# Operands of the next phase loaded into buffers that the last tile has freed, at three changes of phase

## The chip, the cores and the metric

The kernel runs on one core of one Trainium2 chip. The metric is the time of one execution in microseconds (us). 2980.24 is the median of three runs (2979.38 to 2980.86).

## The reference, cut to what matters

A batch of 1024 rows goes through two encoders, an attention over four states per row, an output projection, an "interference" of the four states, and a small network on top.

```python
def enc(W1, b1, g, be, W2, b2):                      # two encoders, er and ei; x is (1024, 2048)
    h = gelu(_ln(x @ W1.T + b1, g, be))               # HID = 2048
    return (h @ W2.T + b2).reshape(Bsz, N, D)         # N = 4 states of D = 512
sr, si = enc(er...), enc(ei...)
qr, kr, vr = (heads(sr @ W.T + b) for W in (Wq_r, Wk_r, Wv_r))     # 8 heads of 64
qi, ki, vi = (heads(si @ W.T + b) for W in (Wq_i, Wk_i, Wv_i))
ar = qr kr + qi ki;  ai = qi kr - qr ki               # 4 x 4 scores per head and row
w = softmax(sqrt(ar ** 2 + ai ** 2 + 1e-08) * HD ** (-0.5))
attn_r, attn_i = (w vr) @ Wo_r.T + bo_r, (w vi) @ Wo_i.T + bo_i
R = attn_r int_Wr - attn_i int_Wi;  I = attn_r int_Wi + attn_i int_Wr
f = cos(phase between the states) * strength;  sup = sum of f * (R, I), normalised
amp = |sup meas|;  z = gelu(_ln(amp @ post_W.T + post_b))
y = relu(relu([z, x] @ W_top1 + b_top1) @ W_top2 + b_top2) @ W_top3
```

## The kernel before, in words

The program is four blocks that follow one another: `encoders_phase`, `attention_phase`, `output_projection_phase`, `interference_and_top_phase`. A block ends when every engine has come to its end; each engine then passes a barrier (the wait for `barrier_Pool_Activation_PE_DVE_SP_release` in the order listings) and branches to its part of the next block. The buffers in SBUF belong to a block, so they are given back and taken anew at each change. Every fp32 operand of TensorE is split in a high and a low part (fp32r), and each product is three matmuls (`PARTS`): high by high, high by low, low by high.

**Encoders.** 68 output tiles of 128 features by 1024 rows, each the sum over 16 slices of the input, so 96 matmuls of 512 columns (L242). The moving operand lies whole in SBUF (`mov_hi`, `mov_lo`, 64 KB per partition each). The weights come in four pieces per tile through `w_stage` (SyncE, L136); GpSimd splits a piece (L218, L221) as soon as TensorE has used the piece before it in that place (`piece_used`). ScalarE evicts each tile (L292) and stores it to `u_scratch` (L295). During the last seven pairs of tiles three idle engines also split weights that later blocks need ("later" jobs): SyncE loads one (L193), ScalarE rounds it (L371), VectorE takes the remainder (L496), ScalarE stores both parts to `later_scratch` (L376). There are 21 jobs, three to a pair. The matrices of the attention (`in_qkv`) are not among them. At the end ScalarE waits for all these stores and for those of the tiles.

**Attention.** Eight tiles of 128 rows. SyncE loads the states `sr`, `si` of a tile (L608, four slices each), VectorE splits them (L846, L852: the cast and the remainder). Tile 0 also needs the six matrices: SyncE loads each (L620, 1 MB), ScalarE rounds it (L756), VectorE takes the remainder (`low_mat`, L835). TensorE then makes 16 bank fills for q and k and 8 for v, 12 matmuls each (L662), the scores (L686) and the weighted sums (L699); the first two fills of tile t+1 are put before and after the sums of tile t. SyncE stores the result by head (`store_o`, L625) and at the end waits for these stores.

**Output projection.** Eight tiles, 96 matmuls each (L1145), over the loaded and split result (L1077, L1102, L1104) and the two `wo` matrices, whose parts come from `later_scratch` (`load_later_matrix`, L1014, 512 KB a transfer). ScalarE and VectorE write both parts of the outcome (L1163, L1119), ScalarE stores it (L1168) and at the end waits for the stores. GpSimd meanwhile loads and splits interference weights.

**Interference and top.** 16 units of 96 matmuls (L1502) over four chunks of `a_parts` that SyncE loads from `attn_scratch` (L1394), then the measurement and top layers.

## Time and profile before

| | |
|---|---|
| time, median of three runs | 2980.24 us |
| the profiled execution: its time, and its span in the profile | 2982.07 us, 2980.3 us |
| TensorE matmuls, busy | 2851.1 us (96%), 14416 |
| VectorE, ScalarE, GpSimd busy | 1169.8, 932.8, 904.2 us |
| mean granted TensorE clock | 0.979 of full speed |
| moved by DMA | 394.79 MB, mean 132 GB/s |

Busy time of an engine is the sum over its instructions; matmuls overlap, so each reads 0.39 us while one starts every 0.23 us. A clock of 0.50 is 1.2 GHz, 1.00 is 2.4 GHz. In a timeline row the first number is the start in us from the span's start, the second the time that the row covers, and the brackets hold the idle time of that engine before the row and what ended it.

### The profile page before, as it was taken

Reading aid. Unit: us, or ns where it says so; the run is one execution under the profiler, and the core shown is the slowest. Engines: PE = TensorE matmul, PEld = TensorE weight load, DVE = VectorE, ACT = ScalarE, POOL = GpSimd, SP = SyncE. Lnnn points to the kernel's source line nnn. Section 1 sums busy time; section 2 is a strip of 40 time slices with the busy share of each in tenths; the row PEclk is TensorE's granted clock in tenths of the full one; section 3 lists DMA queues with packets and bytes.
Section 4 is the critical chain, followed back from the end, with each engine's and each line's share of the span. In section 5 each row is a group of like instructions: output and inputs, shape, how many; then the busy total and the mean of one; then the engine's idle time right before and its main releaser. Section 6 shows DMA issues by size and latency. Waiting matters only on the chain. (4 is left out here: it accounts for less than half of the span.)

```text
span 2980.3 us, 37877 instructions
## 1 busy us (share of the span) xinstructions
PE 2851.1 (96%) x14416; PEld 2324.1 (78%) x14416; DVE 1169.8 (39%) x1206; ACT 932.8 (31%) x1260; POOL 904.2 (30%) x634
## 2 busy tenths in 40 slices
PE   8999999999999999999959999999979989899897
PEld 6888887788888888888848888888868868678775
DVE  4232356543323203000033232233336529787835
ACT  2000011100221202011125656566523225565722
POOL 5555546575445545444441000000004100100000
PEclk9999999999999999999979999999989999999998
DMA  5222215422444525445450111111059855756311
GB/s 188 71 74 70 77 65 173 171 92 71 130 150 164 183 70 187 157 150 201 172 198 30 35 49 56 56 56 56 29 174 335 277 213 196 264 208 222 117 47 64
DMA packets 156110, 394.79 MB, mean 132 GB/s; under 512 B 15761, under 2 KB 53649, under 8 KB 140306
## 3 DMA queue, kind: packets, MB, share of 16 engines
q1 hardware_dynamic: 128994, 272.26, 28.6%
q10 hardware_dynamic: 22576, 109.06, 9.2%
q0 software_dynamic: 4480, 12.65, 1.3%
q8 instruction: 39, 0.64, 0.1%
q14 instruction: 21, 0.17, 0.0%
HBM read 264.94 MB, written 128.98 MB: 132 GB/s over the span
## 5 line engine op out<-in xcount | busy, mean ns | idle before, releaser
L242 PE MATMUL ps<-mov_hi,w_hi 128*128 128x512 f32 x2176 | 674.9, 391 | 18.1 <-DVE mov_lo L401 12.3
L242 PE MATMUL ps<-mov_hi,w_lo 128*128 128x512 f32 x2176 | 671.5, 390 | 0.0
L242 PE MATMUL ps<-mov_lo,w_hi 128*128 128x512 f32 x2176 | 671.3, 390 | 0.0
L218 POOL TENSOR_TENSOR w_hi<-w_stage,zeros 128x512 fp32r<-128x512 f32 x272 | 383.1, 1408 | 663.1 <-PE ps L242 504.0
L242 PEld LDWEIGHTS ps<-mov_hi,w_hi 128*128 128x128 f32 x2176 | 408.9, 188 | 107.9 <-issue 13.0
L242 PEld LDWEIGHTS ps<-mov_lo,w_hi 128*128 128x128 f32 x2176 | 409.6, 188 | 85.5
L242 PEld LDWEIGHTS ps<-mov_hi,w_lo 128*128 128x128 f32 x2176 | 409.3, 188 | 85.3
L221 POOL TENSOR_TENSOR w_lo<-w_stage,w_hi 128x512 fp32r<-128x512 f32 x272 | 426.3, 1567 | 21.3
L292 ACT ACTIVATE out_sb<-ps,bias_cols 128x1024 f32<-128x1024 f32 x68 | 76.0, 1118 | 1055.3 <-PE ps L242 1055.3
L1502 PE MATMUL ri_banks<-int_hi,a_parts 128*128 128x512 f32 x1024 | 329.1, 401 | 22.1 <-DMA a_parts<-attn_scratch 16.8
L1502 PEld LDWEIGHTS ri_banks<-int_hi,a_parts 128*128 128x128 f32 x1024 | 195.2, 191 | 73.4 <-DMA a_parts<-attn_scratch 19.5
L1502 PE MATMUL ri_banks<-int_lo,a_parts 128*128 128x512 f32 x512 | 204.8, 400 | 0.0
L771 ACT ACTIVATE k_both<-banks,qk_bias 64x512 f32<-64x512 f32 x256 | 175.1, 684 | 78.9 <-PE banks L662 76.2
L972 POOL DMA_DIRECT2D int_stage<-in_int_w x8 | 5.5, 693 | 636.4 <-DVE o_lo L1104 634.6
L415 DVE TENSOR_TENSOR dev<-out_sb,shift 128x1024 f32<-128x1024 f32 x30 | 40.7, 1358 | 397.2 <-ACT out_sb L292 397.2
L860 DVE TENSOR_TENSOR masked<-ps_x,same_row 128x256 f32<-128x256 f32 x64 | 27.2, 425 | 353.8 <-PE ps_x L686 353.8
L496 DVE TENSOR_TENSOR later<-load_sb,later 128x1024 fp32r<-128x1024 f32 x21 | 25.1, 1224 | 308.8 <-ACT later L371 308.8
L401 DVE TENSOR_TENSOR mov_lo<-load_sb,mov_hi 128x1024 fp32r<-128x1024 f32 x48 | 75.9, 1604 | 169.4 <-ACT mov_hi L327 168.9
L662 PE MATMUL banks<-sr_hi,qkv_hi 128*128 128x512 f32 x256 | 104.3, 407 | 32.8 <-DVE qkv_lo L835 28.1
L1145 PE MATMUL wo_banks<-o_hi,wo_hi 128*128 128x512 f32 x256 | 101.0, 394 | 17.7 <-DMA wo_lo<-later_scratch 17.7
L1502 PEld LDWEIGHTS ri_banks<-int_lo,a_parts 128*128 128x128 f32 x512 | 97.8, 191 | 23.2
L459 DVE TENSOR_TENSOR load_sb<-load_sb,mean_bc 128x1024 f32<-128x1024 f32 x32 | 49.2, 1539 | 143.3 <-DMA load_sb<-u_scratch 143.3
(206 smaller groups left out, 3950.6 us busy)
## 6 DMA issues: line engine op xcount, KB each, us to landing
w_stage<-in_w_enc SPq DMA_DIRECT2D x272, 256.0 KB, 2.8
a_parts<-attn_scratch SPq DMA_DIRECT2D x64, 1024.0 KB, 4.9
u_scratch<-out_sb ACTq DMA_DIRECT2D x68, 512.0 KB, 2.6
attn_scratch<-attn_sb ACTq DMA_DIRECT2D x32, 1024.0 KB, 7.6
later_scratch<-later ACTq DMA_DIRECT2D x21, 1024.0 KB, 7.2
load_sb<-u_scratch SPq DMA_DIRECT2D x32, 512.0 KB, 5.2
h_scratch<-load_sb ACTq DMA_DIRECT2D x32, 512.0 KB, 5.0
load_sb<-h_scratch SPq DMA_DIRECT2D x32, 512.0 KB, 4.8
```

The source lines that it names most:

```text
L218: pool.tensor_tensor(w[0][:, q, :], w_stage[:, q, :], zeros[:], ALU.add) \
L221: pool.tensor_tensor(w[1][:, q, :], w_stage[:, q, :], w[0][:, q, :].bitcast(F32), ALU.subtract).then_inc(w_split, 1)
L242: last = pe.matmul(ps[:, j, half * HALF:(half + 1) * HALF], w[wp][:, q, kk * P:(kk + 1) * P], mov[mp][:, k, half * HALF:(half + 1) * HALF] ...
L292: act.activation(out_sb[:, j, :], ps[:, j, :], ACT.Identity, bias=bias[:, bass.ds(tile, 1)]).then_inc(tile_out, 1)
L401: dve.tensor_tensor(mov[1][:, k, :], load_sb[:, k % PLACES, :], mov[0][:, k, :].bitcast(F32), ALU.subtract) \
L415: dve.tensor_tensor(dev[:], out_sb[:, j, :], shift[:], ALU.subtract).then_inc(centred, 1)
L459: dve.tensor_tensor(load_sb[:, j, :], load_sb[:, j, :], mean_bc[:], ALU.subtract) \
L662: last = pe.matmul(banks[:, x % BANKS, :], lhs, rhs, start=n == 0, stop=n == len(products) - 1)
L771: return act.activation(dst.rearrange("p g x -> p (g x)"), banks[src, (4 * et + m) % BANKS, :], ACT.Identity, scale=scale, bias=qk_bias[sr ...
L860: dve.tensor_tensor(masked[:].rearrange("p g m b -> p (g m) b"), ps_scores.rearrange("p (x b) -> p x b", b=GR), same_row[:].unsqueeze(1).b ...
L1145: last = pe.matmul(banks[:, DK * c + et, :], wts[wp][:, c, k, et * P:(et + 1) * P], o[op][:, c, k, :], start=n == 0, stop=n == 3 * DK - 1)
L1502: last = pe.matmul(banks[:, j, n, :, :].rearrange("p c e -> p (c e)"), a[:, x, ap, k, n * P:(n + 1) * P], int_w.parts[wp][:, n, KH * kh + ...
```

## The change

The blocks stay, and so does the barrier between them. What changes:

- **Buffers and semaphores across blocks.** The encoders' buffers are laid out anew so that the attention's buffers fall on parts that free up early (`AttentionBuffers`: state staging over `load_sb`, `sr` parts over the "later" buffers, the six matrices over the two `mov` buffers). The same is done for the two following blocks (`ProjectionBuffers`, `FinishBuffers`). Semaphores of transfers that cross a block's end live in `Links`.
- **Split beforehand.** The six attention matrices become twelve more "later" jobs (33 in all), six to a pair over five pairs and three in the sixth; they are loaded back as parts, 2 MB each in place of 1 MB, and L756 and L835 go away.
- **Encoders to attention.** SyncE loads `sr` and three of the four slices of `si`, and then each matrix as the piece of the last tile that read its place is used (`FREED_BY`). VectorE splits `sr` in the encoders' block. The last `si` slice, which needs the last tile's store, is loaded after the barrier.
- **Attention to projection.** When the last tile's q and k fills are done, SyncE loads `o` of tile 0 and both `wo` matrices, before it issues the last tile's stores; VectorE splits half of `o` in the attention's block.
- **Projection to interference.** SyncE loads the four `a_parts` chunks of tile 0 after the last `o` has been split, two of them after the first half of the last tile's matmuls.
- **Waits for stores.** They move from the end of a block to the start of the next, on the engines that need them; TensorE has none.

SyncE (the DMA queue of L136, L193, L608 and L620), end of the encoders' block and start of the attention's, before:

```order
L193 DMA load_sb<-in_later 128x1024
L197 REGISTER_ALU
L197 COMPARE_AND_BRANCH
L49 UNCONDITIONAL_BRANCH
L599 UNCONDITIONAL_BRANCH [waits barrier_Pool_Activation_PE_DVE_SP_release]
L601 ISA
L602 DMA qk_bias<-in_qk_bias 128x16
L603 DMA v_bias<-in_v_bias 128x8
L604 DMA ids<-in_ids 128x32
L608 DMA sr_stage<-u_scratch 128x4x128 x4
L620 DMA k_both<-in_qkv 128x2048 x2
L608 DMA si_stage<-u_scratch 128x4x128 x4
```

and in the changed kernel (L124 is `load_s`, L1127 is `load_later_matrix`; `qkv` is the buffer of the matrices' parts):

```order
L124 DMA sr_stage<-u_scratch 128x4x128 x3
L295 DMA w_stage<-in_w_enc 128x512 [waits w_split] x4
L124 DMA si_stage<-u_scratch 128x4x128 [waits u_stored1,u_stored0]
L124 DMA si_stage<-u_scratch 128x4x128 x2
L1127 DMA qkv<-later_scratch 128x1024 [waits piece_used]
L1127 DMA qkv<-later_scratch 128x1024 x3
L1127 DMA qkv<-later_scratch 128x1024 [waits piece_used]
L1127 DMA qkv<-later_scratch 128x1024 x3
...
L206 UNCONDITIONAL_BRANCH
L742 UNCONDITIONAL_BRANCH [waits barrier_Pool_Activation_PE_DVE_SP_release]
L124 DMA si_stage<-u_scratch 128x4x128 [waits s_i_loaded,u_stored1,u_stored0]
```

All state and matrix loads but one slice now stand ahead of the barrier, and the slice stands behind all 24 matrix transfers.

SyncE, end of the attention's block, before (its last branch waits for the stores of `o`):

```order
L625 DMA o_scratch<-o_sb 128x512 [waits o_out] x8
L522 UNCONDITIONAL_BRANCH [waits o_stored2,o_stored3,o_stored1,o_stored0]
L1068 UNCONDITIONAL_BRANCH [waits barrier_Pool_Activation_PE_DVE_SP_release]
L1070 DMA wo_bias<-in_wo_bias 128x8
L1077 DMA o_stage<-o_scratch 64x4x512 x2
L1014 DMA wo_hi<-later_scratch 128x1024
```

and in the changed kernel (L161 is `load_o`, L755 `store_o`):

```order
L161 DMA o_stage<-o_scratch 64x4x512 [waits o_stored3,o_stored2,bank_full,o_stored1,o_stored0]
L161 DMA o_stage<-o_scratch 64x4x512
L1127 DMA wo<-later_scratch 128x1024 x4
L161 DMA o_stage<-o_scratch 64x4x512 x2
L1127 DMA wo<-later_scratch 128x1024 x4
L755 DMA o_scratch<-o_sb 128x512 [waits o_out] x8
L695 UNCONDITIONAL_BRANCH
L1226 UNCONDITIONAL_BRANCH [waits barrier_Pool_Activation_PE_DVE_SP_release]
L1229 UNCONDITIONAL_BRANCH [waits o_stored2,o_stored3,o_stored1,o_stored0]
```

The loads of the projection's first operands have moved ahead of the last tile's eight stores, and the wait for the stores behind the barrier.

The diff, cut to its core (line numbers left out; the new classes hold the buffers named above):

```diff
+SPLIT_PLACES = 3
+SPLIT_PER_PAIR = 2 * SPLIT_PLACES
...
-LATER_INT, LATER_MR, LATER_MI, LATER_POST, LATER_TOP1, LATER_TOP2, LATER_WO, SPLITS = 0, 8, 10, 12, 14, 16, 17, 21
...
+(LATER_QKV, LATER_INT, LATER_MR, LATER_MI, LATER_POST, LATER_TOP1, LATER_TOP2, LATER_WO,
+ SPLITS) = 0, 12, 20, 22, 24, 26, 28, 29, 33
...
+    PLACE = (4, 5, 2, 3, 0, 1)
+    FREED_BY = (0, 1, 2, 3, 0, 1)
...
+    def load_mat(self, eng, scr, m):
+        load_later_matrix(eng, scr["later"], LATER_QKV + 2 * m, [self.part(x, m) for x in range(2)],
+                          self.links.mat_loaded[m])
...
-            with sp.Fori(EI2 + 1, END) as i:
-                weights(2 * i)
-                for c in range(2):
-                    load_later(i, c)
-                weights(2 * i + 1)
-                for c in range(2, SPLIT_PER_PAIR):
-                    load_later(i, c)
+            with sp.Fori(EI2 + 1, END - 2) as i:
+                for j in range(2):
+                    weights(2 * i + j)
+                    for c in range(SPLIT_PLACES):
+                        load_later(i, SPLIT_PLACES * j + c)
+            weights(2 * (END - 2))
+            for c in range(SPLIT_PLACES):
+                load_later(END - 2, c)
+            weights(2 * (END - 2) + 1)
+            weights(2 * (END - 1))
+            sp.wait_ge(later_split, SPLIT_PLACES + SPLITS)
+            sp.wait_ge(load_used[3], filled_before(2, KT - 1) + 1)
+            att.load_s(sp, scr, 0, 0)
+            weights(2 * (END - 1) + 1)
+            sp.wait_ge(stored[0], 16 * (ALL_TILES // 2))
+            sp.wait_ge(stored[1], 16 * (ALL_TILES // 2 - 1))
+            att.load_s(sp, scr, 0, 1, ks=range(DK - 1))
+            for m in range(6):
+                sp.wait_ge(piece_used, PIECES * (ALL_TILES - 1) + att.FREED_BY[m] + 1)
+                att.load_mat(sp, scr, m)
...
+            with act.Fori(EI2 + 1, END - 2) as i:
+                for j in range(2):
+                    out(j, 2 * i + j, i, summed=False)
+                    later_jobs(i, range(SPLIT_PLACES * j, SPLIT_PLACES * (j + 1)))
+            out(0, 2 * (END - 2), END - 2, summed=False)
+            later_jobs(END - 2, range(SPLIT_PLACES))
+            out(1, 2 * (END - 2) + 1, END - 2, summed=False)
             for j in range(2):
-                act.wait_ge(stored[j], 16 * (ALL_TILES // 2))
                 act.wait_ge(gelu_stored[j], 16 * KT)
+            for j in range(2):
+                out(j, 2 * (END - 1) + j, END - 1, summed=False)
...
+            for c in range(SPLIT_PLACES):
+                dve.wait_ge(later_stored[c], 16 * (SPLITS // SPLIT_PLACES + 1))
+            dve.wait_ge(links.s_loaded[0], 16 * DK)
+            att.split_s(dve, 0, 0)
...
         @block.sync
         def _(sp):
+            for j in range(2):
+                sp.wait_ge(links.u_stored[j], 16 * (ALL_TILES // 2))
+            sp.wait_ge(s_loaded[1], 16 * (DK - 1))
+            att.load_s(sp, scr, 0, 1, ks=range(DK - 1, DK))
...
-            for m in range(6):
-                if m == 0:
-                    load_s(0, 0)
-                if m == 2:
-                    load_s(0, 1)
-                if m >= 4:
-                    sp.wait_ge(mat_split, m - 1)
-                sp.dma_start(mat_stage[m], t["qkv"][m]).then_inc(mat_loaded[m % 4], 16)
...
             with sp.Fori(0, ROW_TILES - 1) as tile:
                 for c in range(2):
                     sp.wait_ge(s_split, 2 * tile + c + 1)
-                    load_s(tile + 1, c)
+                    att.load_s(sp, scr, tile + 1, c)
                 store_o(tile)
+            for j in range(OUTS):
+                sp.wait_ge(o_stored[j], 16 * (HEADS // OUTS + 1))
+            sp.wait_ge(bank_full, FILLS * ROW_TILES + 4 * DK)
+            for c in range(2):
+                proj.load_o(sp, scr, 0, c)
+                proj.load_wo(sp, scr, c)
             store_o(ROW_TILES - 1)
-            for j in range(OUTS):
-                sp.wait_ge(o_stored[j], 16 * (HEADS // OUTS * ROW_TILES + 1))
...
-                pe.wait_ge(mat_split, m + 1)
+                pe.wait_ge(mat_loaded[m], 64)
...
-            for m in range(6):
-                act.wait_ge(mat_loaded[m % 4], 16 * (m // 4 + 1))
-                act.activation(mat_hi[m], mat_stage[m], ACT.Copy).then_inc(mat_rounded, 1)
...
-            def low_mat(m):
-                dve.wait_ge(mat_rounded, m + 1)
-                dve.tensor_tensor(mat_lo[m], mat_stage[m], mat_hi[m].bitcast(F32),
-                                  ALU.subtract).then_inc(mat_split, 1)
...
+                else:
+                    proj.split_o(dve, 0, 0)
...
-            split_s(0, 0)
-            for m in range(2):
-                low_mat(m)
-            split_s(0, 1)
-            for m in range(2, 6):
-                low_mat(m)
+            dve.wait_ge(s_loaded[1], 16 * (DK - 1))
+            att.split_s(dve, 0, 1, range(DK - 1))
+            dve.wait_ge(s_loaded[1], 16 * DK)
+            att.split_s(dve, 0, 1, range(DK - 1, DK))
...
+        def wait_attention_stored(eng):
+            for j in range(links.O_PLACES):
+                eng.wait_ge(links.o_stored[j], 16 * (HEADS // links.O_PLACES * ROW_TILES + 1))
...
-            for c in range(2):
-                load(0, c, first=True)
-                load_later_matrix(sp, scr["later"], LATER_WO + 2 * c, [w[:, c, :, :] for w in wts], wo_loaded[c])
+            wait_attention_stored(sp)
             with sp.Fori(1, ROW_TILES) as tile:
                 for c in range(2):
-                    load(tile, c)
+                    sp.wait_ge(o_split, 2 * (tile - 1) + c + 1)
+                    proj.load_o(sp, scr, tile, c)
+            for kh in range(2):
+                sp.wait_ge(attn_stored[kh], 16 * 3)
+            sp.wait_ge(o_split, 2 * ROW_TILES)
+            for x in range(2):
+                finish.load_chunk(sp, scr, 0, x)
+            sp.wait_ge(bank_full, FILLS * ROW_TILES + DK)
+            for x in range(2, 4):
+                finish.load_chunk(sp, scr, 0, x)
...
-            for c in range(2):
-                split_o(0, c)
-            dve.wait_ge(bias_loaded, 16)
+            split_o(0, 1)
+            wait_attention_stored(dve)
...
-            for j in range(SLOTS):
-                act.wait_ge(attn_stored[j], 16 * (2 * ROW_TILES + 1))
...
+        def wait_projection_stored(eng):
+            for j in range(2):
+                eng.wait_ge(links.attn_stored[j], 16 * (2 * ROW_TILES + 1))
...
-            load_a(0, 0, first=True)
+            wait_projection_stored(sp)
```

## Rows read from the trace of the kernel before

**Rows 1.** The page, part 1: busy time, share of the span, instructions.

```profile
PE 2851.1 (96%) x14416; PEld 2324.1 (78%) x14416; DVE 1169.8 (39%) x1206; ACT 932.8 (31%) x1260; POOL 904.2 (30%) x634
```

**Rows 2.** Who waited for whom, TensorE: us in total, times, longest us.

```profile
PE banks L662 <- DVE qkv_lo L835: 30.0, 2, 28.1
PE wo_banks L1145 <- DMA wo_lo<-later_scratch: 17.7, 1, 17.7
PE ri_banks L1502 <- DMA a_parts<-attn_scratch: 16.8, 7, 10.9
...
PE ri_banks L1502 <- issue: 5.3, 1, 5.3
...
PE banks L662 <- ACT q_cat L771: 4.7, 1, 4.7
```

**Rows 3.** Timeline of TensorE at the three changes, and one short gap.

```profile
502.94 0.73 PE L242 MATMUL ps<-mov_hi,w_hi 128*128 128x512 f32 x2 [1.57 <-POOL w_lo L221]
...
1540.32 0.77 PE L662 MATMUL banks<-sr_hi,qkv_hi 128*128 128x512 f32 x1 [28.10 <-DVE qkv_lo L835]
...
1549.52 0.49 PE L662 MATMUL banks<-si_hi,qkv_hi 128*128 128x512 f32 x1 [1.92 <-DVE qkv_lo L835]
...
1570.06 0.65 PE L686 MATMUL ps_x<-k_both,q_cat 128*32 128x64 f32 x32
...
2213.53 0.79 PE L1145 MATMUL wo_banks<-o_hi,wo_hi 128*128 128x512 f32 x1 [17.73 <-DMA wo_lo<-later_scratch]
...
2401.65 0.80 PE L1502 MATMUL ri_banks<-int_hi,a_parts 128*128 128x512 f32 x1 [10.93 <-DMA a_parts<-attn_scratch]
```

**Rows 4.** Windows: us, busy of each engine, granted clock, DMA share, GB/s.

```profile
500.00:506.00 6.00, 4.43 (x20) 3.35 (x19) 3.31 (x2) 1.11 (x1) 5.58 (x4) 1.00 0.65 219
...
1550.00:1551.00 1.00, 1.00 (x6) 0.77 (x5) 1.00 (x1) 0.00 (x0) 0.69 (x2) 0.77 0.76 131
1553.00:1554.00 1.00, 1.00 (x4) 0.71 (x3) 0.00 (x0) 0.00 (x0) 0.81 (x1) 0.52 0.93 346
2199.00:2200.00 1.00, 0.00 (x0) 0.00 (x0) 0.00 (x0) 0.00 (x0) 0.00 (x0) 0.54 0.01 2
2219.00:2220.00 1.00, 1.00 (x5) 0.81 (x4) 0.97 (x2) 0.69 (x1) 0.00 (x0) 0.72 1.02 406
...
2407.00:2408.00 1.00, 1.00 (x5) 0.83 (x4) 0.00 (x0) 0.00 (x0) 0.00 (x0) 0.85 1.03 434
```

**Rows 5.** Ends of blocks: last issues, a last store's landing, SyncE's first issue.

```profile
2195.66 1.35 SPq L625 DMA_DIRECT2D o_scratch<-o_sb  x2
...
2392.45 0.34 ACTq L1168 DMA_DIRECT2D attn_scratch<-attn_sb  x1
...
DMA to landing us min/median/max: 3.9/3.9/3.9
...
2396.86 2.04 SPq L1394 DMA_DIRECT2D a_parts<-attn_scratch  x4
```

**Rows 6.** DMA: a transfer of a part of `wo`, and two windows.

```profile
wo_lo<-later_scratch SPq DMA_DIRECT2D x4, 512.0 KB, 13.3
...
1533.00:1536.00 3.00, 0.00 (x0) 0.00 (x0) 3.00 (x8) 0.02 (x1) 2.39 (x3) 0.50 1.04 417
...
1528.00:1546.00 18.00, 5.68 (x18) 4.64 (x19) 11.54 (x17) 4.79 (x3) 14.65 (x12) 0.56 1.05 343
```

**Rows 7.** Groups of instructions, 1512 to 1545 us: the split of four state slices.

```profile
L852 DVE TENSOR_TENSOR sr_lo<-sr_stage,sr_hi 128x512 fp32r<-128x512 f32 x4 | 2.5, 686 | 0.0
...
L846 DVE CAST sr_hi<-sr_stage 128x512 fp32r<-128x512 f32 x4 | 1.5, 437 | 5.4 <-DMA sr_stage<-u_scratch 5.4
```

**Rows 8.** End of the encoders: half a weight split, two "later" remainders, `w_stage` landings.

```profile
1491.92 1.30 POOL L221 TENSOR_TENSOR w_lo<-w_stage,w_hi 128x512 fp32r<-128x512 f32 x1
...
1493.56 2.36 DVE L496 TENSOR_TENSOR later<-load_sb,later 128x1024 fp32r<-128x1024 f32 x2 [20.62 <-ACT later L371]
...
DMA to landing us min/median/max: 2.6/2.8/8.1
```

More of the change, by code:

```diff
@@ new lines, with __init__, sem @@
+SETS = 4
+GROUPS = 16
+GR = P // GROUPS
+TOKENS = 4 * GR
+SUBS = GROUPS // SETS
+NB = N * P
+ROW_TILES = B // P
+DK = D // P
+KH = DK // 2
+EH = D // 2
+class Links:
+    O_PLACES = 4
+    def __init__(self, ctx, nc):
+        def sem(name):
+            return ctx.enter_context(nc.semaphore(name))
+        self.mat_loaded = [sem(f"mat_loaded{m}") for m in range(6)]
+        self.s_loaded = [sem(f"s_{c}_loaded") for c in "ri"]
+        self.s_rounded = sem("s_rounded")
+        self.s_split = sem("s_split")
+        self.u_stored = [sem(f"u_stored{j}") for j in range(2)]
+        self.o_stored = [sem(f"o_stored{j}") for j in range(self.O_PLACES)]
+        self.wo_loaded = [sem(f"wo_loaded{c}") for c in range(2)]
+        self.o_loaded = [sem(f"o_loaded{c}") for c in range(2)]
+        self.o_rounded = sem("o_rounded")
+        self.o_split = sem("o_split")
+        self.attn_stored = [sem(f"attn_stored{j}") for j in range(2)]
+        self.a_loaded = [sem(f"a_loaded{x}") for x in range(4)]
@@ L53, in encoders_phase @@
+def encoders_phase(nc, t, scr, att_ctx, att_consts, links):
+    with ExitStack() as ctx:
         sems = []
@@ L91, in encoders_phase @@
         tile_out = sem("tile_out")
-        stored = [sem(f"stored{j}") for j in range(2)]
+        stored = links.u_stored
         centred = sem("centred")
@@ L188, in _ @@
             fill(2, EI2)
+            att_consts.load(sp, t)
             def load_later(i, c):
@@ L581, in attention_phase @@
         o_out = sem("o_out")
-        o_stored = [sem(f"o_stored{j}") for j in range(OUTS)]
         block = ctx.enter_context(nc.Block())
@@ L1044, in sem, with output_projection_phase @@
+def output_projection_phase(nc, t, scr, int_w, consts, links, proj, finish):
+    with ExitStack() as ctx:
         def sem(name):
@@ L1259, in interference_and_top_phase @@
         banks = ctx.enter_context(nc.psum_tensor("ri_banks", [P, 2, N, 2, EH], F32))
-        a_loaded = [sem(f"a_loaded{x}") for x in range(CHUNKS)]
+        a_loaded = links.a_loaded
         chunk_used = sem("chunk_used")
```

457 lines of the change are left out of this document (240 added, 217 removed).

## The prediction, made before the changed kernel was run

> **What bounds the kernel now.** I read the page first: TensorE is busy in 96% of the span, every other engine in 40% or less [rows 1]. So only what TensorE waits for, or does at the low clock, can change the time. Next the waits of TensorE: its three longest stand one at each change of phase, 28.1, 17.7 and 10.9 us [rows 2]. The timeline places them: the gaps end at 1540.32, 2213.53 and 2401.65, so they begin at 1512.2, 2195.8 and 2390.7 [rows 3]. I call these three moments, the end of a phase's last matmul, T1, T2 and T3. Last, the windows show the second cost of a gap: the granted clock falls to 0.50 about 3 us into it (54% of 2199 to 2200, that is 3.3 us after T2) and comes back only after the work has restarted [rows 4].
>
> **What each change costs today.** The measure is the delay of the following work against a TensorE that never stopped.
>
> Between T2's restart and T3 lie 768 matmuls in 177.2 us [rows 3]. Their first part ran at 1.2 GHz until about 2219.6 [rows 4], 6.1 us, half of it lost. (177.2 - 3.0) / 768 = 0.227 us is the pitch at full clock.
>
> - T1: from the first fill to the first score are six fills of 12 matmuls, 72 x 0.227 = 16.3 us. The first score starts at 1570.06 [rows 3]. Lost: 1570.1 - 1512.2 - 16.3 = **41.5 us**. In it are the gap of 28.1, gaps of 1.9 and 4.7 (the latter for ScalarE, which still has matrices to round) [rows 2, 3], and half clock.
> - T2: 17.7 + 3.0 = **20.7 us**.
> - T3: 10.9, and half clock until about 2407.3 [rows 3, 4], 5.7 us, half lost, 2.8: **13.7 us**.
>
> Together 75.9 us. Everything behind a change hangs on TensorE's progress, so I take the end to move by what is saved.
>
> **T1 in the changed kernel.** The work hidden: 12 more "later" jobs and the split of `sr` run on ScalarE and VectorE beside the last tiles; that cover I examine below. The new path: matrices 0, 1 and 2 are issued during the last tile, after its first, second and third quarter (5.4 us each), and are in or nearly in at T1. Matrices 3, 4 and 5 are issued at T1, in the code's order, although the places of 4 and 5 were free much earlier. They are 12 transfers of 512 KB [rows 6]. SyncE issues four in 2.04 us [rows 5], so 12 take 6.1 us, and only then does it reach the barrier. The barrier costs 0.5 us: the last projection store is issued at 2392.45 and lands 3.9 later, at 2396.35, and SyncE issues the next block's load at 2396.86 [rows 5]. TensorE starts at about T1 + 6.7, at half clock, and makes the two fills of q and k of `sr` by about T1 + 14. Then it needs `si` whole. Its last slice is queued behind the 12 transfers: 12 x 0.524 MB, plus 0.26 MB of the slice, plus 0.52 MB of the last tile's own store make 7.1 MB. The rate is bounded by the two windows, 417 GB/s (large rows) and 343 GB/s (with strided states and GpSimd's gathers) [rows 6]: 17.0 to 20.7 us, after a lead of about 2.0 (the fastest `w_stage` landing, 2.6, less 256 KB at 417 GB/s, 0.6) [rows 6, 8]. Landing at T1 + 19.1 to 22.8; I take the middle, 20.9, as the queue holds both kinds. Its cast and remainder take 0.44 + 0.69 us [rows 7], with 0.1 between: the third fill starts at T1 + 22.1 (20.3 to 24.0). To the first score are then four fills, 48 x 0.227 = 10.9, and half clock for 3.4 us (after the short gap of 1.92, from 1550.2 to about 1553.6 [rows 3, 4]) to 6.1, costing 1.7 to 3.0; I take 2.3. Lost: 22.1 + 10.9 + 2.3 - 16.3 = **19.0 us** (16.6 to 21.6).
>
> The trace reached 417 GB/s from HBM [rows 6]. The Trainium skill, "DMA: Bandwidth & Descriptors", section "Specifications", puts one core's HBM limit near 358 GB/s; by that the 7.1 MB would take an estimated 19.8 us, and the loss would be 0.9 us more than my sum. I go by the trace.
>
> **T2.** The 6.3 MB of `o` and `wo` are issued when the last q/k fill is done, at least the eight v fills (96 x 0.227 = 21.8 us) and the weighted sums before T2, against 18 us of transfer at the low rate; both waits of the first projection matmul are then met before T2. VectorE's split of half of `o`, as many elements as four state slices, takes the place of their 4.0 us [rows 7], which the other tiles have there. What is left is the barrier: SyncE issues the last `o` store until 2197.0 [rows 5], plus 0.5: TensorE restarts at T2 + 1.7. Whether the clock falls is open: it did after a gap of 1.92 us and did not after 1.57 (1.00 in that window) [rows 3, 4]. I take the fall, nearer by row, 1.7 us: **3.4 us** (1.7 to 4.7).
>
> **T3.** Two chunks are issued when the last `o` is split, two after half of the last tile, 48 x 0.227 = 10.9 us before T3; 2.1 MB at 343 GB/s are 6.1 us and the lead 2.0, so they land within the tile. The last arrival at the barrier is ScalarE, whose last store is issued until 2392.8 [rows 5], plus 0.5: T3 + 2.6. Half clock for 3.4 to 5.7 us costs 1.7 to 2.8, say 2.2: **4.8 us** (2.6 if the clock holds, to 5.4).
>
> **Sum.** 19.0 + 3.4 + 4.8 = 27.2 us remain of 75.9, so 48.7 us are saved (44.2 to 55.0). The profiled execution took 2982.07 us, giving 2933.4; it stood 1.8 above the median 2980.24. Against the median: **2931.5 us**.
>
> **The cover in the encoders.** Between T1 - 300 us and T1 - 50 us each tile (21.8 us) now carries 1.0 MB of weights, three loads of 0.5, three stores of 1.0 and 0.5 of output, 6.3 MB. SyncE is in order: a "later" load waits for the split of the job three before it, which ends 4.3 us into the next tile (1493.56 + 1.2, with the tile begun at 1490.4 [rows 8]); so the next tile's four weight pieces are issued about 6.8 us into a tile, behind three loads. Had they the worst landing seen, 8.1 us, and 4 more for the loads ahead, the first would land at 19; its split takes two instructions of 1.30 us, 2.7 in all [rows 8], ready at 21.7, just as TensorE wants it; later pieces have 5.4 us each. I cost this at nothing: at 417 GB/s all of a tile's bytes are done by then, and the worst landing already had competing stores.
>
> **Rivals.**
>
> *Weights starved (slower).* Place: the w pieces of ten tiles before T1. If 5.8 MB (all but the output), begun 6.2 us into the tile, move at only 219 GB/s, the rate of the window at 500 us [rows 4], the last byte lands at 32.7; the first piece, three pieces (3.6 us) earlier, at 29.1, split at 31.8: 10.0 us late, ten times 100 us, and the kernel takes 2931.5 + 100 = 3032 us. It decides the sign from 4.9 us a tile. Against it: `w_stage` landings of 2.8 us in the median beside the same kinds of transfer [rows 8], and 417 GB/s in a window [rows 6]. Chance 3%. The mild form, 2 us a tile, gives 2951 us: 7%.
>
> *TensorE stalls on entering a block.* Such waits have been hidden by the gaps; the trace has one stall of 5.3 us on TensorE, put down to "issue", that nothing in the profile ends [rows 2]. If entering costs that at T2 and T3 (at T1 it hides in the wait for `si`), 10.6 us come back: 2942 us. Against it: SyncE issues 0.5 us after the last landing [rows 5]. Chance 15%. The Trainium skill, "Runtime: NRT & Kernel Launch", section "Instruction fetch mechanics", says that a taken branch outside the fetched pages makes the engine wait for a fetch; it speaks against the change, and whether TensorE's entry is such a branch no row shows.
>
> *The `si` slice does not queue.* If it lands as a lone transfer after the barrier, split at about T1 + 11, TensorE does not wait: T1 loses the late start and the half clock, 6.7 + 3.0 = 9.7 in place of 19.0, so 2922 us. Against it: the wait for `wo_lo` grew with its place in the queue (median landing 13.3 for 512 KB [rows 6]). Chance 4%.
>
> *The change does not do what it says at one or two places* (a preload still late). Only T2 and T3 work: 2980.2 - 26.2 = 2954; 2%. At none, within 0.2%: 1%.
>
> **Chances and range.** My forecast has 68%. A measurement of this kernel can tell about 0.2%, 6 us, from no change. All cases but the starved (3%) and the void (1%) are faster; I add a point to "same" for milder starving that just balances: faster 0.95, same 0.02, slower 0.03. The range holds the forecast (68%) and the entry stall (15%): from 2924, just under 2980.2 - 55.0, to 2945, above 2942 by its own uncertainty.
>
> **What would show it.** T1: 24 matrix transfers ahead of the barrier, TensorE restarting near T1 + 7, a second gap of 7 to 9 us ending with the remainder of the last `si` slice, the first score at T1 + 35. T2: a gap under 2.5 us, no wait for `wo`. T3: a gap near 2.6 us, no wait for `a_parts`. No wait of TensorE for `w_lo` in the ten tiles before T1. The prediction is wrong if a gap ends with GpSimd's `w_lo`, if a restart comes more than 2 us after the last engine's arrival, or if the total saved lies outside 35 to 56 us.

## The result: faster by 21 us, forecast 49

The changed kernel takes **2958.5 us** in the median of four runs (2955.7 to 2958.8), the kernel before 2979.8: a ratio of 0.993, 95% interval 0.991 to 0.994. The forecast was 2931.5 us, in a range of 2924 to 2945. The sign was right, the number too low by 27 us. The profiled execution is the fastest of the four, 2955.71 us, with a span of 2953.9 us, 26.4 shorter than the span before; the account by stages below is of that execution, the medians differ by 21.4.

The page, its line of busy time:

```profile
PE 2866.1 (97%) x14416; PEld 2320.3 (79%) x14416; DVE 1201.8 (41%) x1212; ACT 932.3 (32%) x1266; POOL 920.9 (31%) x634
```

As many matmuls as before [rows 1], but 15 us more of TensorE time. The waits of TensorE (us in total, times, longest):

```profile
PE banks L798 <- DVE si_lo L137: 7.8, 1, 7.8
PE banks L798 <- ACTq L884: 7.6, 1, 7.6
PE ps L419 <- POOL w_lo L398: 6.9, 7, 1.6
...
PE ri_banks L1619 <- ACTq L1793: 4.1, 1, 4.1
...
PE wo_banks L1294 <- PEq L1284: 2.1, 1, 2.1
```

The three large gaps [rows 2] are 7.6 and 7.8 (T1), 2.1 (T2) and 4.1 us (T3). The timeline of TensorE at the three places:

```profile
1527.17 0.62 PE L419 MATMUL ps<-mov_hi,w_lo 128*128 128x512 f32 x2
1535.40 0.76 PE L798 MATMUL banks<-sr_hi,qkv 128*128 128x512 f32 x1 [7.61 <-ACTq L884]
...
1551.85 0.79 PE L798 MATMUL banks<-si_hi,qkv 128*128 128x512 f32 x1 [7.82 <-DVE si_lo L137]
...
1564.70 0.65 PE L822 MATMUL ps_x<-k_both,q_cat 128*32 128x64 f32 x32
...
2197.84 2.33 PE L1294 MATMUL wo_banks<-o_r,wo 128*128 128x512 f32 x9 [2.10 <-PEq L1284]
...
2376.32 0.79 PE L1619 MATMUL ri_banks<-int_hi,a_parts 128*128 128x512 f32 x1 [4.11 <-ACTq L1793]
```

So T1 is now 1527.8, where it was 1512.2 [rows 3]: the encoders, in which the prediction saw nothing change, end 15.6 us later. Stage by stage, each from first and last matmul of a stage:

| | before | after | saved |
|---|---|---|---|
| start to T1 | 1512.2 | 1527.8 | -15.6 |
| T1 to the first score | 57.8 | 36.9 | 20.9 |
| first score to T2 | 625.7 | 631.0 | -5.3 |
| T2 to T3 | 194.9 | 176.5 | 18.4 |
| T3 to the end | 589.6 | 581.7 | 7.9 |

The second and the last two lines are what was forecast, near enough. The first and the third are two stages that lost time, most of it all along. Where it goes is seen far from any change of phase, at 150 us, where both programs do the same. ScalarE's evictions of every second tile, before:

```profile
149.21 1.12 ACT L292 ACTIVATE out_sb<-ps,bias_cols 128x1024 f32<-128x1024 f32 x1 [20.49 <-PE ps L242]
...
366.81 1.12 ACT L292 ACTIVATE out_sb<-ps,bias_cols 128x1024 f32<-128x1024 f32 x1 [20.49 <-PE ps L242]
```

and after:

```profile
148.87 1.12 ACT L469 ACTIVATE out_sb<-ps,bias_cols 128x1024 f32<-128x1024 f32 x1 [20.70 <-PE ps L419]
...
368.61 1.12 ACT L469 ACTIVATE out_sb<-ps,bias_cols 128x1024 f32<-128x1024 f32 x1 [20.70 <-PE ps L419]
```

Five pairs of tiles take 217.60 us before and 219.74 after. A pair is 192 matmuls: 226.7 ns from one start to the next before, **228.9 after**, at the full granted clock and with no wait in between. Over 6528 matmuls that is 14.5 us. The windows of the same 50 us say it once more, 222 matmuls before and 220 after (columns: window, length, PE, PEld, DVE, ACT, POOL busy with counts, granted clock, DMA share, GB/s):

```profile
100.00:150.00 50.00, 50.00 (x222) 41.44 (x221) 13.53 (x8) 3.03 (x3) 28.41 (x19) 1.00 0.21 68
```

```profile
100.00:150.00 50.00, 50.00 (x220) 41.00 (x220) 13.54 (x8) 3.35 (x3) 28.07 (x19) 1.00 0.22 68
```

What differs there is where the buffers lie in SBUF. The change lays them out anew, and by the addresses that the program assigns the two operands of an encoder matmul, which before started a multiple of 8192 bytes apart in a partition, now start 64 bytes more than a multiple of 256 apart (`mov_hi` at 94176, `w_hi` at 25504).

### The profile page after: what moved, and what is told of

Its sections match the earlier page's. It is cut to its first block and busy times, and to the rows that moved or that the text cites. A ratio compares the mean times of both kernels' runs of the same rounds, so it can differ in the third digit from the quotient of the medians.

```text
span 2953.9 us, 37961 instructions
## 1 busy us (share of the span) xinstructions
PE 2866.1 (97%) x14416; PEld 2320.3 (79%) x14416; DVE 1201.8 (41%) x1212; ACT 932.3 (32%) x1266; POOL 920.9 (31%) x634
## 3 DMA queue, kind: packets, MB, share of 16 engines
q1 hardware_dynamic: 133314, 284.85, 29.5%
## 5 line engine op out<-in xcount | busy, mean ns | idle before, releaser
L395 POOL TENSOR_TENSOR w_hi<-w_stage,zeros 128x512 fp32r<-128x512 f32 x272 | 395.6, 1454 | 651.9 <-PE ps L419 394.7
L398 POOL TENSOR_TENSOR w_lo<-w_stage,w_hi 128x512 fp32r<-128x512 f32 x272 | 441.7, 1624 | 21.3
L469 ACT ACTIVATE out_sb<-ps,bias_cols 128x1024 f32<-128x1024 f32 x68 | 75.9, 1117 | 1058.0 <-PE ps L419 1058.0
L798 PE MATMUL banks<-sr_hi,qkv 128*128 128x512 f32 x512 | 171.3, 403 | 7.6 <-ACTq L884 7.6
L973 DVE TENSOR_TENSOR masked<-ps_x,same_row 128x256 f32<-128x256 f32 x64 | 27.2, 425 | 363.4 <-PE ps_x L822 363.4
L798 PE MATMUL banks<-si_hi,qkv 128*128 128x512 f32 x512 | 167.5, 398 | 7.8 <-DVE si_lo L137 7.8
L673 DVE TENSOR_TENSOR later<-load_sb,later 128x1024 fp32r<-128x1024 f32 x33 | 66.6, 2069 | 214.0 <-ACT later L549 214.0
L798 PEld LDWEIGHTS banks<-sr_hi,qkv 128*128 128x128 f32 x512 | 97.4, 190 | 32.1 <-issue 8.0
L798 PEld LDWEIGHTS banks<-si_hi,qkv 128*128 128x128 f32 x512 | 96.8, 189 | 30.5 <-issue 8.3
```

The source lines that it names most:

```text
L395: pool.tensor_tensor(w[0][:, q, :], w_stage[:, q, :], zeros[:], ALU.add) \
L398: pool.tensor_tensor(w[1][:, q, :], w_stage[:, q, :], w[0][:, q, :].bitcast(F32), ALU.subtract).then_inc(w_split, 1)
L469: act.activation(out_sb[:, j, :], ps[:, j, :], ACT.Identity, bias=bias[:, bass.ds(tile, 1)]).then_inc(tile_out, 1)
L673: dve.tensor_tensor(later[:, c, 1, :], load_sb[:, c, :], later[:, c, 0, :].bitcast(F32), ALU.subtract).then_inc(later_split, 1)
L798: last = pe.matmul(banks[:, x % BANKS, :], lhs, rhs, start=n == 0, stop=n == len(products) - 1)
L973: dve.tensor_tensor(masked[:].rearrange("p g m b -> p (g m) b"), ps_scores.rearrange("p (x b) -> p x b", b=GR), same_row[:].unsqueeze(1).b ...
```

## Experiments: where the operands lie

Mean start-to-start times below are taken over the stretch from 100 to 350 us (encoders) and from 2440 to 2530 us (interference), at a granted clock of 1.00. "Distance" is the start of the moving operand less that of the weights, modulo 256 bytes.

**e1_apart_0.** The distance made a multiple of 512 in all phases.

```diff
+            buf("skew", [P, 112])
             mov = [buf("mov_hi", ...), buf("mov_lo", ...)]
...
-        sb("attention_gap", [P, 64])
+        sb("attention_gap", [P, 176])
-        sb("projection_gap", [P, (76864 + 2 * 16384 - 106496) // 4])
+        sb("projection_gap", [P, (77312 + 2 * 16384 - 106496) // 4])
-        sb("finish_gap", [P, 16])
+        sb("finish_gap", [P, 128])
```

> The changed kernel with 448 bytes a partition put between its lower and its upper buffers, so that the two operands of every matmul (weights and moving) start a multiple of 512 bytes apart, as in the encoders and the attention of the kernel before. Nothing else differs. In the trace of the changed kernel the encoders' matmuls start 228.9 ns apart on the mean (226.7 before), so a pair of tiles takes 43.94 us (43.51 before), from the first pair on; attention 230.1 (227.5 before), interference 233.3 in both kernels. Theory A, the distance of the two operands' starts sets the pitch: pair 43.51 us, end of the encoders 14.5 us earlier (near 1513), attention tile 80.2 us, interference 226.7 ns, which is 1536 x 6.7 ns = 10 us more; in all 2958.5 - 14.5 - 6 - 10 = 2928 us (2924 to 2932). Theory B, what counts is that each buffer starts at an odd multiple of 32 bytes: those starts stay, so 2958 us. Theory C, the pitch has nothing to do with addresses (more transfers, another program layout): 2958 us, pair 43.94.

Measured: 2935.7 us (2934.0 to 2937.9), ratio 0.985 [0.983, 0.986]. Two rows of ScalarE again, five pairs in 217.60 us:

```profile
150.10 1.12 ACT L470 ACTIVATE out_sb<-ps,bias_cols 128x1024 f32<-128x1024 f32 x1 [20.49 <-PE ps L420]
...
367.70 1.12 ACT L470 ACTIVATE out_sb<-ps,bias_cols 128x1024 f32<-128x1024 f32 x1 [20.49 <-PE ps L420]
```

Attention, from first score to T2, is back at 625.7 us, and the interference falls from 233.3 to 226.7 ns: T3 to the end takes 572.9 us, 8.8 less than in the changed kernel and 16.7 less than before. The same 50 us of the interference hold 216 matmuls in the kernel before and 223 in e1:

```profile
2450.00:2500.00 50.00, 50.00 (x216) 40.23 (x215) 44.66 (x39) 28.73 (x46) 0.00 (x0) 1.00 0.57 199
```

```profile
2450.00:2500.00 50.00, 50.00 (x223) 41.39 (x222) 46.06 (x40) 29.16 (x46) 0.00 (x0) 1.00 0.61 202
```

Theory A holds, B and C fall. The changed kernel has both cases side by side in its attention, at the same time and with the same instruction: the matrices start at 94176, `sr_hi` at 66464 and `si_hi` at 192480, which is 192 and 0 bytes modulo 256. Between 1600 us and T2 its q and k matmuls over `sr` start 233.4 ns apart and those over `si` about 228; in e1 both take 227 to 228. Only the sum missed (2935.7, outside the 2924 to 2932 of theory A): the encoders ended at 1520.6, not near 1513. The section on the weights takes that up.

**e2_shift_32.** Every buffer moved by 32 bytes, distances kept.

```diff
         self.wo_bias = sb("wo_bias", [P, 2, DK])
+        sb("shift_all", [P, 8])
```

> The changed kernel with 32 bytes a partition put ahead of all buffers of the phases, so that every one starts at a multiple of 64 bytes, while the distances between operands stay as they are (64 bytes more than a multiple of 512 in the encoders). Theory A (distance): nothing changes, 2958 us, pair 43.94 us. Theory B (start at an odd multiple of 32 bytes): pair 43.51, attention as before, interference 226.7 ns, 2928 us. Theory C: 2958 us.

Measured: 2960.5 us (2957.8 to 2964.7), 228.9 ns in the encoders and 233.3 in the interference, as in the changed kernel. Where both operands start does not matter here, as long as their distance stays.

**e3_apart_256**, **e3b_apart_128**, **e10_apart_32** and **e11_apart_192.** As e1, with 48, 16, 56 and 32 elements in place of 112.

> As e1_apart_0, but with 192 bytes between lower and upper buffers, so that the operands start 256 bytes more than a multiple of 512 apart. Theory A with 512 bytes as its period (a weight row of 128 elements): slow as the changed kernel, pair 43.94 or worse, 2958 us. Theory A with a period of 128 or 256 bytes: pair 43.51, 2928 us. B and C: 2958 us.

> As e1_apart_0, but moving operands start 128 bytes more than a multiple of 256 above the weights (moving less weights: 128). So far the mean start-to-start of the encoders' matmuls was 226.7 ns at 0 (e1, e3, before), 228.9 at 64 (after, e2) and 233.3 at 192 (e4, and the attention's sr matmuls of the changed kernel), modulo 256. If the period is 256 bytes, 128 is slow too: between 228.9 and 233.3 ns. If the period is 128 bytes and the difference of 64 and 192 has another cause, it is 226.7 ns and the kernel takes 2936 us.

> As e1_apart_0, with moving less weights at 32 bytes modulo 256. Seen so far in the encoders, start to start: 226.7 ns at 0, 228.9 at 64, 232.4 at 128 (e3b_apart_128), 233.3 at 192 (e4_before_64). Theory: the cost grows with the distance, 227 to 228 ns, and the kernel takes 2936 to 2943 us. Rival: any distance but 0 costs at least as much as 64 does, 229 ns or more, 2958 us.

> As e1_apart_0, with moving less weights at 192 bytes modulo 256, as in the encoders of e4_before_64, but in the layout of the changed kernel. Theory: the distance alone decides: 233.3 ns in the encoders, as there. Rival: the placement on a row counts too, and the number differs by over 1 ns. In the attention the roles turn: matmuls with the states as weights and the matrices moving stand at 192, those with the states moving at 64.

Measured, one run each: 2936.4, 2973.7, 2981.1 and 2974.6 us. So 256 bytes apart is as good as 512 (e3), and 128 is not (e3b): of the periods proposed, 256 is left.

**e4_before_64** does to the kernel before what the change did to it, by one line:

```diff
+        sb("skew", [P, 16])
         w_stage = sb("w_stage", [P, PIECES, KQ * P])
```

> The kernel before with 64 bytes a partition between the moving operands (mov_hi, mov_lo) and the weights of the encoders; all else as before. Theory A: pair 43.94 us in place of 43.51, the encoders' end 14.5 us later, 2980 + 14.5 = 2994 us. Theory B: all starts stay multiples of 64 bytes, 2980 us. Theory C: 2980 us.

Measured: 3016.3 us, ratio 1.012 [1.010, 1.014]. Its ScalarE rows:

```profile
151.40 1.12 ACT L293 ACTIVATE out_sb<-ps,bias_cols 128x1024 f32<-128x1024 f32 x1 [21.13 <-PE ps L243]
...
375.40 1.12 ACT L293 ACTIVATE out_sb<-ps,bias_cols 128x1024 f32<-128x1024 f32 x1 [21.13 <-PE ps L243]
```

Five pairs in 224.00 us, 233.3 ns. That is more than twice what was expected (the encoders end at 1549.5, 37 us late): here the weights moved up, so the distance is -64, that is 192, and 192 does not cost what 64 does. All distances, in order:

| distance, bytes | encoders, ns | interference, ns |
|---|---|---|
| 0 | 226.7 (before, e1, e3) | 226.7 (e1, e3, e12) |
| 32 | 233.3 (e10) | |
| 64 | 228.9 (after, e2) | 228.9 (e11) |
| 128 | 232.4 (e3b) | 232.4 (e3b) |
| 192 | 233.3 (e4, e11) | 233.3 (after, e2) |
| 224 | | 233.3 (before, e4, e10) |

The same distance gives the same number in both phases, in every layout tried and in both kernels. That it grows with the distance, as e10 was expected to show, is wrong: 32 bytes cost as much as 192, and its time is 2981 us where 2936 to 2943 were expected. 64 is the mildest of those tried besides 0.

**e12_before_a_parts.** The kernel before had the cost too, in its last phase.

```diff
+        sb("skew", [P, 56])
         a = sb("a_parts", [P, CHUNKS, 2, KH, NB], F32R)
```

> The kernel before with 224 bytes a partition ahead of a_parts and nothing else: in its interference phase the moving int stood 224 bytes (modulo 256) above the weights a_parts, and the matmuls started 233.3 ns apart; now the distance is a multiple of 256. Theory A: 226.7 ns there; 1536 matmuls x 6.6 ns = 10 us, less what already hid in waits for a_parts (e1_apart_0 gained 8.7 us between T3 and the end): 2980 - 9 = 2971 us (2969 to 2973). Rival: in this phase the waits behind the matmuls take it all up: 2980 us.

Measured: 2974.4 us (2971.6 to 2977.6, ten runs), ratio 0.998 [0.997, 0.999]. In its profile the matmuls come 226.7 ns apart, and from TensorE's restart after T3 to the end it is 570.1 us, 578.6 before. So the profile shows 8.5 us of the 9 expected; the medians show 7.0, which is outside the 2969 to 2973 expected, but nearer to them than to the rival's 2980.

## Experiments: the weights in the last encoder tiles

With the pitch mended, e1 still ended the encoders 8.4 us late. Its timeline of TensorE at the start of a tile, one of ten alike between 1250 and 1455 us:

```profile
1453.78 0.61 PE L420 MATMUL ps<-mov_hi,w_lo 128*128 128x512 f32 x2
1454.96 0.73 PE L420 MATMUL ps<-mov_hi,w_hi 128*128 128x512 f32 x2 [0.56 <-POOL w_lo L399]
1455.53 0.63 PE L420 MATMUL ps<-mov_lo,w_hi 128*128 128x512 f32 x2
```

The wait reads 0.56, but from start to start it is 1.18 us for two matmuls of 0.227 each: 0.73 us lost, since the bar of a matmul reaches over the start of the next. In the changed kernel GpSimd waits for the weights' DMA itself there (1250 to 1500 us; line, names, shapes, count, busy and mean, idle before them):

```profile
L395 POOL TENSOR_TENSOR w_hi<-w_stage,zeros 128x512 fp32r<-128x512 f32 x46 | 72.9, 1585 | 109.6 <-DMA w_stage<-in_w_enc 100.3 <-PE ps L419 9.3
```

and SyncE's timeline has the reason, weights behind three loads:

```profile
1398.16 4.81 SPq L354 DMA_DIRECT2D load_sb<-in_later  x3
1403.26 6.16 SPq L295 DMA_DIRECT2D w_stage<-in_w_enc  x4
```

The median landing of a weight piece there is 7.8 us, 2.8 before [rows 8]. The size of the loss varies from execution to execution: with the same encoders T1 stands at 1520.6 in e1, 1518.4 in e3, 1521.7 in e5 and 1516.9 in e8, 4.7 to 9.5 us after the 1512.2 of the kernel before.

**e7_scalar_loads** (on e5_values_last, below). ScalarE issues the loads of the "later" jobs:

```diff
-                    for c in range(SPLIT_PLACES):
-                        load_later(i, SPLIT_PLACES * j + c)
...
                     act.wait_ge(later_split, SPLIT_PLACES + job + 1)
+                    if more:
+                        act.dma_start(load_sb[:, place, :], t["later"][job + SPLIT_PLACES]) \
+                            .then_inc(later_loaded[place], 16)
                     act.dma_start(scr["later"][job],
```

> On e5_values_last: the loads of the 'later' jobs are issued by ScalarE, each as soon as its place has been split, and no longer by SyncE, whose queue then holds only weights there. In e1_apart_0 each of ten tiles from 1250 to 1455 us begins with a wait of about 0.65 us for w_lo, and the encoders end 8.4 us later than in the kernel before. Theory: SyncE stood at a 'later' load with the next weights behind it; the ten waits go, 6.5 us less than e5_values_last. Rival: the weights are late because 6 jobs a pair fill the DMA rings; then the waits stay (same as e5_values_last) or grow, since the loads now come earlier.

Measured: 2922.0 us (2920.8 to 2924.8), 7.1 less than e5. Between 1240 and 1500 us no wait of TensorE is left, and GpSimd (1250 to 1490 us) reads:

```profile
L387 POOL TENSOR_TENSOR w_hi<-w_stage,zeros 128x512 fp32r<-128x512 f32 x44 | 66.0, 1501 | 112.8 <-PE ps L411 112.8
```

GpSimd waits for TensorE again, as it should, the median landing is 3.1 us, and T1 is 1513.7. The jobs and their bytes are the same; what changed is their place in the queues, so the rival, that their number makes the weights late, falls. In the changed kernel itself the same weights came late too: between 1240 and 1500 us its matmuls took 5.0 us more than their pitch makes, start to start, those of e1 6.4 and those of e7 none. That its encoders end only about 1 us later than the pitch explains is because it lost 3.8 us less elsewhere than the kernel before: 2.3 between 450 and 620 us, where TensorE waits for VectorE and GpSimd in both, and 1.5 in the first 100, where the kernel before had some half clock and the changed one none. The first 50 us, before:

```profile
0.00:50.00 50.00, 37.65 (x140) 29.26 (x141) 26.75 (x19) 19.36 (x18) 28.09 (x25) 0.93 0.72 243
```

and after:

```profile
0.00:50.00 50.00, 36.72 (x146) 28.46 (x147) 27.93 (x19) 19.37 (x18) 28.10 (x26) 1.00 0.70 243
```

## Experiments: T1, and the stores

**e5_values_last** (on e1_apart_0):

```diff
-            for m in range(6):
+            for m in range(4):
                 sp.wait_ge(piece_used, PIECES * (ALL_TILES - 1) + att.FREED_BY[m] + 1)
...
             att.load_s(sp, scr, 0, 1, ks=range(DK - 1, DK))
+            for m in range(4, 6):
+                att.load_mat(sp, scr, m)
```

> On e1_apart_0 (2935.7 us): only matrices 0 to 3 are loaded by SyncE in the encoders' last tile; 4 and 5 (the values', first needed after 16 fills) are loaded at the attention's start, behind the last slice of si. In the changed kernel the last output store of the encoders was issued at T1 + 1.2 us and the si slice, which waits for it, only at T1 + 9.1; the slice landed near T1 + 23. Theory: both stand in a queue of 12 matrix transfers. With four in it: SyncE reaches the barrier at T1 + 2, TensorE restarts at T1 + 3, the store lands at T1 + 7 and the slice at T1 + 10, before the two fills of sr are done at T1 + 11.5; no second gap; first score at T1 + 22.4 in place of T1 + 37: 14.5 us less, 2921 us (2918 to 2925). Rival: the slice is late of itself (its store and a fixed delay, no queue): the second gap grows by what the first shrinks, 2935 us.

Measured: 2929.1 us (2927.6 to 2930.9), 6.6 less than e1 where 14.5 were expected. TensorE restarts at T1 + 2.9, as expected, but a second gap stays:

```profile
1524.55 0.77 PE L801 MATMUL banks<-sr_hi,qkv 128*128 128x512 f32 x1 [2.86 <-ACTq L887]
...
1537.22 0.79 PE L801 MATMUL banks<-si_hi,qkv 128*128 128x512 f32 x1 [5.59 <-DVE si_lo L137]
```

SyncE's timeline tells why:

```profile
1505.41 18.06 SPq L1130 DMA_DIRECT2D qkv<-later_scratch  x16
1530.72 0.38 SPq L124 DMA_DIRECT2D si_stage<-u_scratch  x1
```

The slice is issued at T1 + 9.0, as in the changed kernel (T1 + 9.1), where SyncE issued its last matrix transfer almost 5 us later (T1 + 6.6, here T1 + 1.8). It waits for the last output store, which lands 7.8 us after its issue here and 7.9 there. So half of the theory fell: fewer transfers did not speed up the store. The other half held: the slice itself took 13.4 us to land in the changed kernel and 5.5 at most here.

**e9_slice_direct** (on e7) takes the store out of the path:

```diff
+            act.activation(att.s_stage[1][:, DK - 1, N - 1, :], ps[:, 1, 0:P], ACT.Identity,
+                           bias=bias[:, ALL_TILES - 1:ALL_TILES]).then_inc(links.si_last, 1)
```

The other three states of that slice are loaded during the last tile, with the other slices; SyncE and ScalarE wait for the store later. The matrices 4 and 5 are issued first in the attention's block.

> On e7_scalar_loads (2922.0 us), in which the second gap at T1 is still 7.9 us: the last output store of the encoders (issued T1 + 1.2) landed only 8.7 us after its issue, although 4 matrix transfers and no longer 12 stood around it; the si slice went out at T1 + 9.8, and the third fill began at T1 + 16.2. Here nothing waits for that round trip: ScalarE writes the 128 columns of the last tile that the slice holds straight from PSUM into the staged slice at T1 + 1.5, and the other three quarters of the slice are loaded a tile earlier. Theory: the split of si ends near T1 + 7.5 (DVE enters at T1 + 3, three slices at 1.13 us, then the last), the fills of sr end at T1 + 8.3, so no second gap and no second fall of the clock: 7.9 + 2.5 = 10 us less, 2912 us (2910 to 2915). Rival: matrices 2 and 3 have not landed by T1 + 8.3 (3 is issued until T1 + 2); then a gap ends with DMA qkv and 4 to 5 us are saved, 2917 us.

Measured: **2913.3 us** (2908.4 to 2915.5, five runs), ratio 0.977 [0.976, 0.979]: 8.7 us less than e7, near the theory's 10. The waits of TensorE between 1510 and 1560 us are one:

```profile
PE banks L797 <- ACTq L883: 2.9, 1, 2.9
```

The first score stands at T1 + 20.8, 16.3 of which are the six fills. It is the fastest version here.

**e8_wait_stores** (on e5) puts the waits at the ends of two blocks back:

```diff
             store_o(ROW_TILES - 1)
+            for j in range(OUTS):
+                sp.wait_ge(o_stored[j], 16 * (HEADS // OUTS * ROW_TILES + 1))
...
+            for j in range(2):
+                act.wait_ge(attn_stored[j], 16 * (2 * ROW_TILES + 1))
```

> On e5_values_last: at the end of the attention and of the projection the last stores are waited for again, as in the kernel before; the early loads stay. It prices the second half of the change alone. A store lands 3.9 us after its issue; TensorE restarted 2.1 us after T2 and 4.1 after T3. Theory: restart at T2 + 6 and at T3 + 8, and the clock, which held after the gap at T2, falls there too and costs 2.5 us: 3.9 + 2.5 + 3.9 = 10 us more than e5_values_last (8 to 12). Rival: the next block's first operands are not there before the store has landed anyway, so the wait costs under 2 us.

Measured: 2936.1 us (2932.8 to 2937.5), 7.0 more than e5, where 8 to 12 were expected. Its two gaps:

```profile
PE ri_banks L1626 <- ACTq L1800: 7.5, 1, 7.5
PE wo_banks L1299 <- PEq L1289: 4.8, 1, 4.8
```

In e5 they are 4.0 and 2.6. The wait for the store cost 3.5 at T3, near the 3.9 expected, and 2.2 at T2, plus 1.0 of half clock behind it (3.9 and 2.5 expected). Of the 26 us won at T2 and T3 some 7 are thus the missing store waits; the rest I put down to the early loads, by subtraction, as no run has the missing waits without them.

## Why the prediction was wrong, step by step

- **The pitch.** "Between T2's restart and T3 ... 0.227 us is the pitch at full clock" was measured in one phase of one layout and carried over to all of the changed kernel. "Everything behind a change hangs on TensorE's progress, so I take the end to move by what is saved" has in it that TensorE works at the same pace before and after. This is the step that failed: 14.5 us in the encoders and 5.3 in the attention, 19.8 in all. The profiled execution took 2955.7 us where 2933.4 were forecast for it; of these 22.3 us 19.8 are the pitch, 5.0 the late weights of the next point and 2.3 the changes of phase, less nearly 5 that it lost less elsewhere. The other 4.7 of the 27 at the median lie between that execution and the other three, which left no trace. The trace of before had the hint: 233.3 ns in the interference against 226.7 elsewhere, in one kernel, with one instruction.
- **The cover in the encoders**, "I cost this at nothing", failed too. The mild form of the rival, 2 us a tile, is nearest: it was 0.7 us a tile at full pitch, 7.1 us in all (e7), and 5.0 in the changed kernel. Little of it shows in T1, since nearly as much was lost less elsewhere, which nobody forecast: luck. The prediction's own signs of being wrong are both there, waits of TensorE that end with GpSimd's `w_lo` and a total outside 35 to 56 us. By e7 against e5 the doubt was about the right thing, SyncE's order. The working behind it was too hopeful at the start: it has the weights issued 6.8 us into a tile, within 2.0 us. In the tile of the changed kernel that begins at 1394.3 the first is issued at 1403.3, after 8.9 us, and the four take 6.2 (above). The loads ahead of them each wait for one of VectorE's remainders, and the last two of these took 2.3 us each and not 1.2. After that the pieces landed after 7.8 us in the median, near the 8.1 assumed, and each of GpSimd's two instructions took 1.6 us in the mean and no longer 1.3.
- **T1**, forecast loss 19.0: T1 + 36.9 to the first score less 16.3 is 20.6, within its bounds. The restart came at T1 + 7.6 (forecast 6.7): the twelve transfers were issued until T1 + 6.6 and not 6.1, and TensorE started 1.0 us after the last issue and not 0.5. The second gap was 7.8 long (7 to 9), and ended with the remainder of the last slice. Two errors went against each other, and that the sum held is in part luck: the slice was issued at T1 + 9.1 and not at 6.7, because it waits for a store that took 7.9 us to land, a wait that the sum has no term for, and the transfer then took 13.4 us where the sum has 14.2. In the kernel before, the short fall of the clock at T1 lay between 1550.5 and 1554.0, not 1550.2 and 1553.6; its length is as stated.
- **T2**, forecast 3.4: the gap is 2.1 and the clock held (the 768 matmuls behind it take 174.4 us, 0.227 each), so about 2.3. No wait for `wo`, as forecast. That the clock held was not: the fall was taken as likelier.
- **T3**, forecast 4.8: the gap is 4.1 and the clock fell until about 2381.2, half of 4.9 us lost, 6.6 in all. It is above the bound of 5.4. The step that missed is ScalarE's arrival, taken over from the kernel before. Its last store was issued until T3 + 3.3, not T3 + 2.1:

```profile
2367.50 1.27 ACT L1313 ACTIVATE attn_sb<-wo_banks,wo_bias 128x512 fp32r<-128x512 f32 x2 [5.44 <-DMA attn_scratch<-attn_sb]
2369.85 0.34 ACTq L1318 DMA_DIRECT2D attn_scratch<-attn_sb  x1
2372.82 1.26 ACT L1313 ACTIVATE attn_sb<-wo_banks,wo_bias 128x512 fp32r<-128x512 f32 x2 [4.05 <-DMA attn_scratch<-attn_sb]
2375.16 0.34 ACTq L1318 DMA_DIRECT2D attn_scratch<-attn_sb  x1
```

  ScalarE waited twice for an earlier store to free its place in `attn_sb`, and so made two evictions after T3 (2372.2) where the kernel before had one left. The two stores that it waited for, issued at 2357.6 and 2363.1, landed after 9.8 and 9.6 us, against 3.9 in the median of the last tile before: SyncE's four early loads of `a_parts`, issued from 2355.5 to 2362.3, were under way beside them. No run takes these loads away again, so that they are the cause is read from the order in time.
- At the changes of phase together 29.5 us remain of the 75.9 where 27.2 were forecast. That sum was right within 2.3 us; 46.4 were saved there (47.2 by the table, which has the rest of the last phase in it), and 20.9 were given back in the encoders and the attention, where nobody looked.
- **The rivals.** TensorE did not stall on entering a block: at T3 it starts 0.8 us after ScalarE's issue ends (2375.5), and at T1 and T2 1.0 us after SyncE's. The rule of the Trainium skill named in the prediction ("Runtime: NRT & Kernel Launch", "Instruction fetch mechanics") shows no price here. And transfers did go faster than the 358 GB/s of "DMA: Bandwidth & Descriptors", "Specifications", in the Trainium skill: from 1541 to 1542 us the trace has 410.

That window, and the granted clock at T1, T2 and T3 of the changed kernel, one window each:

```profile
1541.00:1542.00 1.00, 1.00 (x4) 0.74 (x3) 0.00 (x0) 0.94 (x2) 0.94 (x1) 0.71 1.01 410
1552.00:1553.00 1.00, 1.00 (x3) 0.81 (x4) 0.01 (x1) 0.00 (x0) 0.76 (x1) 0.50 0.67 155
2199.00:2200.00 1.00, 1.00 (x6) 0.81 (x5) 1.00 (x1) 0.00 (x0) 0.35 (x1) 1.00 0.29 98
2378.00:2379.00 1.00, 1.00 (x3) 0.76 (x3) 0.00 (x0) 0.00 (x0) 0.00 (x0) 0.50 0.40 164
```

## What to carry to other kernels

A change of layout can be a change to every matmul: look first at the pitch in the stages that the change leaves alone (two evictions some pairs of tiles apart are enough), and for matmuls like these keep the moving operand and the weights a multiple of 256 bytes apart in a partition. An in-order queue that gets new work delays what stands behind it, and a queue with room (here ScalarE's) took it at no cost that e7 shows. Where a phase waits for data that went out to memory and comes back, look whether it is still on the chip.
